# Four small squares for attention's running state, and 71 expert tiles per layer

## The edit

The number of tiles per layer falls from 72 to 71, which is the most that 8192 rows in 8 experts can need. The state keeps only the 32x32 square of each group of four heads: 32 columns in place of 128. Its product becomes four products of 32 rows and 32 columns of the array, and each product of keys and values becomes four of 32 array columns that stream 32 columns of values. The mask acts on 64 columns in place of 256. Since 71 is odd, two alternating buffers go by the tile's number in its layer.

```diff
-TILES = (HALVES * SEQ * TOP + E * P) // P
+TILES = (HALVES * SEQ * TOP + E * (P - 1)) // P
...
-FILL = (TILES + SPARE - FILL_AT) // FILL_ROWS
+FILL = -(-(TILES + SPARE - FILL_AT) // FILL_ROWS)
...
-        state = sb("state", [P, 2, C])
-        add = sb("add", [P, AG, C])
+        state = sb("state", [P, 2, HQ * HD])
+        add = sb("add", [P, AG, HQ * HD])
...
-                k2 = (base + k) % 2
+                k2 = k % 2
...
-                    dve.tensor_tensor(add[:], bank[7][:, 0:AT].rearrange("p (a c) -> p a c", a=AG),
-                                      const("block").unsqueeze(1).broadcast_to([P, AG, C]), ALU.mult
-                                      ).then_inc(s_add, 1)
+                    own = const("heads4").unsqueeze(1).unsqueeze(3).broadcast_to([P, AG, HQ, HD])
+                    dve.tensor_tensor(add[:].rearrange("p a (l d) -> p a l d", d=HD),
+                                      bank[7][:, 0:AG * HQ * HD].rearrange("p (a l d) -> p a l d", a=AG, d=HD), own,
+                                      ALU.mult).then_inc(s_add, 1)
...
-                    pe.matmul(bank[4][:, c * P:(c + 1) * P], state[:, c, :], rw[:, p, c, :], start=True, stop=False,
-                              skip_group_check=True)
+                    for q in range(QUADS):
+                        own = slice(32 * q, 32 * q + 32)
+                        pe.matmul(bank[4][own, c * P:(c + 1) * P], state[own, c, :], rw[own, p, c, :],
+                                  start=True, stop=False, skip_group_check=True)
...
-                            mm = pe.matmul(bank[7][:, a * C:(a + 1) * C], kw[:, p, a, :], v_own(p, a),
-                                           start=True, stop=True)
+                            for i in range(QUADS):
+                                mm = pe.matmul(bank[7][32 * i:32 * i + 32, a * HQ * HD:(a + 1) * HQ * HD],
+                                               kw[:, p, a, 32 * i:32 * i + 32], v_own(p, a)[:, i],
+                                               start=True, stop=True)
```

More of the change, by code:

```diff
@@ L344, in macaron @@
         zT = sb("zT", [P, AT])
-        slot_rows = [nc.dram_tensor(f"slot_rows{m}", ((TILES + SPARE) * P, RW), F32, kind="Internal").ap()
+        slot_rows = [nc.dram_tensor(f"slot_rows{m}", ((FILL_AT + FILL * FILL_ROWS) * P, RW), F32, kind="Internal").ap()
                      for m in range(2)]
```

## The program it belongs to

```python
x = x + 0.5 * ffn(layernorm(x))
x = x + attn(layernorm(x))
x = x + 0.5 * ffn(layernorm(x))

# ffn: t is the normalized input, comb the softmax of the two best experts
for e in range(8):
    g = t @ gate_proj[e].T
    u = t @ up_proj[e].T
    out = out + comb[:, e:e + 1] * ((silu(g) * u) @ down_proj[e].T)

# attn: r, k, v by head, in chunks; s is the running state, 8 x 8 for each head
def step(s, chunk):
    rr, kk, vv = chunk
    att = einsum('bhik,bhjk->bhij', rr, kk) * w_mat
    out = att @ vv + einsum('bhik,bhkv->bhiv', rr, s) * wb
    s_new = ws * s + einsum('bhjk,bhjv->bhkv', kk * wk, vv)
    return s_new, out
```

## The kernel as it stood

| | |
|---|---|
| time, median of 3 runs | 783.9 us (779.76 to 784.71) |
| profiled execution | 776.22 us, span 774.4 us |
| mean granted TensorE clock | 0.965 of full speed |
| TensorE matmul busy | 656.8 us, 85% |
| VectorE busy | 496.8 us, 64% |
| ScalarE busy | 380.3 us, 49% |
| GpSimd busy | 299.9 us, 39% |

### Profiler output for the unedited kernel

The page is one execution under the profiler, slowest core; times in us unless marked ns, Lnnn a source line. Parts: engine busy times, 40 slices in busy tenths (PEclk is TensorE's granted clock), DMA queues, the critical chain, the costliest instruction groups (busy, mean ns, idle before and its releaser), DMA issues.

```text
span 774.4 us, 19574 instructions
## 1 busy us (share of the span) xinstructions
PE 656.8 (85%) x5996; PEld 601.2 (78%) x5997; DVE 496.8 (64%) x1607; ACT 380.3 (49%) x798; POOL 299.9 (39%) x339
## 2 busy tenths in 40 slices
PE   0533999999999997999898797496889999999992
PEld 0522999999999996677676676374889999999992
DVE  3677667575333784788889878976486483333474
ACT  3554485643333434565757665263455653333330
POOL 1034661767753434800000000276137627753331
PEclk9999999999999999999999899599799999999996
DMA  9922866768887893100000000011668768887895
GB/s 307 381 104 69 251 190 209 227 202 256 260 256 239 250 317 97 56 2 1 3 2 1 2 2 1 12 52 49 198 205 263 233 208 255 264 255 240 281 322 171
DMA packets 120677, 129.51 MB, mean 167 GB/s; under 512 B 33552, under 2 KB 76688, under 8 KB 120464
## 3 DMA queue, kind: packets, MB, share of 16 engines
q1 hardware_dynamic: 99408, 103.62, 44.4%
q0 software_dynamic: 8704, 17.97, 6.4%
q10 hardware_dynamic: 12480, 6.87, 3.0%
HBM read 98.77 MB, written 29.64 MB: 166 GB/s over the span
## 4 chain that ended last, share of the span: by engine, by line
issue 30%; PE 16%; POOL 8%; DMA 2%; DVE 1%; SPq 0%; POOLq 0%; ACTq 0%; DVEq 0%
PE score_banks L1651 8%; PE bank L1666 5%; POOL slot_rows L586 4%; POOL y_rows L602 4%; PE bank L1651 2%; DMA Y<-y_rows 1%; PE score_banks L1639 1%; DMA y_rows<-ys,back 0%; DMA slot_rows<-n,slot 0%; DMA back<-slot_rows 0%; DVE bn L921 0%; PE bank L1565 0%; PE bank L1579 0%; DVE shared L1260 0%; DVE ys L1274 0%
## 5 line engine op out<-in xcount | busy, mean ns | idle before, releaser
L1651 PE MATMUL score_banks<-xsT,wst 128*128 128x128 f32 x1728 | 219.6, 278 | 0.0
L1651 PEld LDWEIGHTS score_banks<-xsT,wst 128*128 128x128 f32 x1728 | 208.0, 195 | 0.0
L602 POOL DMA_INDIRECT y_rows<-ys,back x144 | 143.0, 993 | 151.4 <-DVE ys L1274 127.2
L1666 PE MATMUL bank<-wd,shared 128*128 x1152 | 152.8, 276 | 5.5 <-DVE ys L1274 5.5
L746 ACT ACTIVATE xsT<-score_banks,cols 128x128 f32<-128x128 f32 x144 | 65.7, 456 | 185.3 <-PE score_banks L1639 182.6
L1666 PEld LDWEIGHTS bank<-wd,shared 128*128 128x128 f32 x1152 | 140.2, 192 | 6.6 <-issue 6.6
L586 POOL DMA_INDIRECT slot_rows<-n,slot x128 | 124.5, 973 | 40.5 <-issue 30.5
L753 ACT ACTIVATE shared<-score_banks 128x512 f32<-128x512 f32 x144 | 85.9, 596 | 54.1 <-PE score_banks L1651 54.0
L572 POOL COPY n<-ids 128x4 int32<-128x4 int32 (+1 forms) x28 | 5.6, 200 | 267.3 <-DVE slot L1154 196.8
L1260 DVE TENSOR_TENSOR shared<-shared,bank 128x512 f32<-128x512 f32 x72 | 49.4, 687 | 70.6 <-PE bank L1651 61.2
L1260 DVE TENSOR_TENSOR shared<-shared,score_banks 128x512 f32<-128x512 f32 x72 | 49.3, 685 | 65.6 <-PE score_banks L1651 50.0
(11 more groups left out here) (199 smaller groups left out, 943.4 us busy)
## 6 DMA issues: line engine op xcount, KB each, us to landing
wst<-in_wg SPq DMA_DIRECT2D x144, 256.0 KB
wst<-in_wu SPq DMA_DIRECT2D x144, 256.0 KB
slot_rows<-Y SPq DMA_DIRECT2D x18, 520.0 KB, 9.4
xs<-slot_rows SPq DMA_DIRECT2D x144, 64.0 KB
Y<-y_rows ACTq DMA_DIRECT2D x22, 256.0 KB, 5.4
Y<-y_rows SPq DMA_DIRECT2D x10, 256.0 KB, 3.4
back<-slot_rows SPq DMA_DIRECT2D x144, 1.0 KB
y_rows<-ys,back POOLq DMA_INDIRECT x144
```

Of the source, the lines that this page charges most:

```text
L602: pool.indirect_dma_start(y_rows, bass.IndirectOffsetOnAxis(back[:, n, 1:2].bitcast(I32), 0), ys[:, n % RING, :], None).then_inc(s_back[(b ...
L1651: mm = pe.matmul(bank[1 + 2 * m + k2][:, c * P:(c + 1) * P], wst[:, w4, m, c * P:(c + 1) * P], xsT[:, k2, :], start=True, stop=True)
L1666: mm = pe.matmul(bank[5][:, 0:C], hidT[:, 1 - k2, c * P:(c + 1) * P], wd[:, bass.ds(at + c * P, C)], start=(c == 0), stop=(c == CH - 1))
```

## On the chip

Run time went down by 1.1%.

| | before | after |
|---|---|---|
| time, median | 784.31 us (779.76 to 785.95, 4 runs) | 772.45 us (767.26 to 777.5, 4 runs) |
| ratio | | 0.9891, 95% interval 0.9844 to 0.9938 |
| profiled execution | 776.22 us, span 774.4 us | 770.98 us, span 769.1 us |

The ratio means 8.5 us less (1.09% of 784.31), with an interval of 4.9 to 12.2 us (0.6 to 1.6%). The kernel is faster, whether by over 1% is not settled, and 772.45 us lies in the forecast range. Single executions of one kernel are some 10 us apart, so the two profiles alone (5.2 us apart) do not size the parts.

What follows compares the result with a forecast made beforehand. The prediction took TensorE as the limit in both expert layers and nearly always busy in attention, where VectorE's savings would shorten TensorE's wait: 783.9 - 5.6 (tiles) - 3 (attention) = 775.3 us, expected 775 us, between 769 and 781.

Steps and rivals of the forecast that it cites:

- the tiles: Both expert layers: one tile fewer in each takes 2 x 2.78 = 5.6 us off TensorE, with nothing in its place.
- Attention's part: Attention steps: small squares leave TensorE about even and shorten VectorE's work, 3 us less over 16 steps.
- TensorE even: Attention's state and key-value products: four times as many instructions at a quarter of the price, so about no change.
- 0.2 us of VectorE's time in each of 16 steps: Attention: shorter mask and update save 0.3 us ahead of the second masking of scores; 0.2 us counted per step, 3 us.
- 26 ns each: Attention's 32 narrow products: price per instruction after the first one's latency; a full 128x128 instruction counts four times that.
- The way to slower: Attention's state products: 32-row products not side by side, 0.6 us more each, 19 us, about 797 us; slower by over 1%: 0.08.

## Afterwards

### Why the prediction was right

The time came out right because most of the gain is the tiles, whose mechanism and price hold. Attention's part came out near the forecast by luck: its terms were wrong, and they cancel.

**The tiles.** The forecast was that TensorE sets the pace of both expert layers, so that one tile fewer in each takes 2 x 2.78 = 5.6 us. That is the larger part of the gain: with the 71 tiles alone the kernel took 0.9937 of the time (0.9903 to 0.9971), 4.9 us less out of 8.5. With eight tiles more per layer than the changed kernel it took 816.47 us, 44.0 us more than 772.45, or 2.75 us for a tile. In the second layer nothing else limits for long stretches: TensorE ran for all 100 us between 600 and 700 us both before and after. In the first layer it has some waits for rows.

The one profile of each kernel hides this in the first layer: from the first to the last down product it has 216.0 us with 72 tiles and 216.0 us with 71. The timeline of the changed kernel shows where most of the tile went in that run (start us, length us, engine, line, operation, idle before and what ended it):

```profile
267.82 1.06 PE L1667 MATMUL bank<-wd,shared 128*128 x8
271.01 0.30 PE L1640 MATMUL score_banks<-consts,xs 128*128 128x128 f32 x1 [2.14 <-DMA back<-slot_rows]
271.15 3.33 PE L1652 MATMUL score_banks<-xsT,wst 128*128 128x128 f32 x16
```

TensorE waited 2.14 us for the rows of a tile, and the gate and up products behind that wait took 3.33 us, where other tiles take 1.95: behind the idle time the granted clock was 0.50 (the 1.2 GHz level) from 272 to 274 us, and 1.00 ahead of it. The kernel before had two waits at the same tiles, 0.51 and 1.18 us, and kept the full clock. Over the first layer TensorE waited 5.9 us for rows, against 4.2 before. Such waits differ from run to run: from the first to the last down product, in five profiles with 72 tiles the first layer had 216.0 to 219.6 us, 217.9 on average, and in two with 71 tiles 216.0 and 215.8. The second layer had 207.6 on average against 205.3 and 204.8.

**Attention: near the right sum, by luck, from wrong terms.** The forecast was 3 us; with the squares alone (attention changed, 72 tiles kept) the kernel took 0.9953 of the time (0.9923 to 0.9983), 3.7 us less. Its terms were: TensorE even, and 0.2 us of VectorE's time in each of 16 steps (of 0.3 us that it saw ahead of the masking of the scores; it gave no reason for the rest). The runs show three terms instead. They are read from one key-value mask to the next, first in a step without extra work, that is without work of the second expert layer, which takes 11.43 us in the kernel before.

First, the narrow products of keys and values are not even. The forecast took 26 ns each from narrow products that stream 128 columns; these stream 32. The first chunk of one step, kernel before:

```profile
347.32 0.59 PE L1694 MATMUL bank<-xT,ago 128*128 128x256 f32 x2
347.75 0.38 PE L1705 MATMUL bank<-rw,state 128*128 128x128 f32 x2
...
348.06 1.08 PE L1710 MATMUL bank<-shared,vz 128*32 128x128 f32 x32
...
349.07 0.71 PE L1766 MATMUL bank<-vz,kw 128*128 128x128 f32 x4
349.62 0.61 PE L1772 MATMUL bank<-consts,yrstd 128*128 128x128 f32 x4
350.16 1.14 PE L1687 MATMUL score_banks<-rx,kT 32*128 32x512 f32 x8
```

The same with the squares alone:

```profile
350.29 0.59 PE L1695 MATMUL bank<-xT,ago 128*128 128x256 f32 x2
350.82 0.42 PE L1708 MATMUL bank<-rw,state 32*32 32x128 f32 x8
...
351.17 1.08 PE L1713 MATMUL bank<-shared,vz 128*32 128x128 f32 x32
...
352.06 0.31 PE L1770 MATMUL bank<-vz,kw 128*32 128x32 f32 x16
352.30 0.71 PE L1777 MATMUL bank<-consts,yrstd 128*128 128x128 f32 x4
352.94 1.14 PE L1688 MATMUL score_banks<-rx,kT 32*128 32x512 f32 x8
```

From the start of the value products to the start of the scores TensorE needs 1.77 us in place of 2.10, 0.33 less. With these products alone made narrow, a step without extra work took 11.10 us in place of 11.43, just that.

Second, VectorE's shorter mask and update are worth 0.30 us in such a step and not 0.2: with them alone it took 11.12 or 11.13 us. They stand ahead of the second masking of scores, as forecast, for which TensorE waits. That wait, in the second chunk, is the last bracket of each row: the kernel before, then the short VectorE operations alone.

```profile
343.22 1.08 PE L1710 MATMUL bank<-shared,vz 128*32 128x128 f32 x32 [0.50 <-DVE shared L1394]
```

```profile
349.76 1.08 PE L1710 MATMUL bank<-shared,vz 128*32 128x128 f32 x32 [0.20 <-DVE shared L1394]
```

The two savings add because they lie on one path in series: VectorE's mask waits for the product right behind the key-value products (0.56 us before and 0.36 us after, in the step shown in the profile after), and VectorE's mask and update hold up TensorE's value products. With both savings, and the state product left as one wide product, the step took 10.80 us.

Third, the narrow state product costs: from the start of the last product ahead of it to the start of the value products it is 0.88 us in place of 0.74 (350.29 to 351.17, 347.32 to 348.06), and the step goes from 10.80 to 10.94 us. Of these 0.14 us, 0.10 lie ahead of its first instruction (0.53 us from the start before it, in place of 0.43). The Trainium skill, TensorEngine Tiling (Array Packing), Key Properties, says that a change of tiling mode drains TensorE; the 0.10 us fit that, though no run here shows a drain as such. In the second chunk of such a step it is hidden, since TensorE would otherwise wait there.

So a step without extra work lost 0.33 + 0.30 - 0.14 = 0.49 us (11.43 to 10.94), and the forecast's 0.2 was too small. But it counted all 16 steps, and those with work of the second expert layer differ in kind.

In three of them a product of that layer's normalization stands between the value products and the key-value products, and there the narrow key-value products save nothing: 13.05 us with or without them, 12.87 and 12.88, 12.25 and 12.26. One such step in the kernel before, then with the key-value products alone made narrow:

```profile
387.39 0.66 PE L1573 MATMUL bank<-consts,n 128*128 128x128 f32 x4
387.89 0.61 PE L1766 MATMUL bank<-vz,kw 128*128 128x128 f32 x4
388.34 0.61 PE L1772 MATMUL bank<-consts,yrstd 128*128 128x128 f32 x4
388.88 1.14 PE L1687 MATMUL score_banks<-rx,kT 32*128 32x512 f32 x8
```

```profile
392.42 0.65 PE L1573 MATMUL bank<-consts,n 128*128 128x128 f32 x4
393.00 0.33 PE L1767 MATMUL bank<-vz,kw 128*32 128x32 f32 x16
393.26 0.71 PE L1774 MATMUL bank<-consts,yrstd 128*128 128x128 f32 x4
393.90 1.14 PE L1687 MATMUL score_banks<-rx,kT 32*128 32x512 f32 x8
```

From the normalization's product to the scores it is 1.49 us before and 1.48 with the narrow ones: they start 0.08 us later behind the 128x128 product, hold TensorE 0.19 us less, and the product behind them holds it 0.10 us more. In a step without extra work they stand right behind the value products, which have the same tile shape, and start 0.12 us earlier than the wide ones. In the step of 12.25 us TensorE shows no wait at all, so VectorE's saving counts for nothing either, while the narrow state product costs in both chunks: the squares made that step 0.27 us longer (12.52).

Between 403 and 432 us two steps in a row have 12.87 and 15.26 us before and 12.86 and 15.26 with the squares. What VectorE saves is lost there because ScalarE holds the path. The kernel before, in the second of the two:

```profile
423.71 0.76 ACT L669 ACTIVATE n2T<-bank,cols 128x512 f32<-128x512 f32 x1
...
424.37 0.37 ACT L811 ACTIVATE sq<-bank 128x256 f32<-128x256 f32 x1
...
424.89 0.59 PE L1733 MATMUL bank<-consts,sq 128*128 128x16 f32 x4 [0.95 <-ACT sq L811]
```

The same with the squares alone:

```profile
425.11 0.76 ACT L669 ACTIVATE n2T<-bank,cols 128x512 f32<-128x512 f32 x1
425.77 0.37 ACT L811 ACTIVATE sq<-bank 128x256 f32<-128x256 f32 x1
...
426.29 0.59 PE L1736 MATMUL bank<-consts,sq 128*128 128x16 f32 x4 [1.10 <-ACT sq L811]
```

ScalarE does the square right behind the normalization's rows, and TensorE waits for it: what the squares save turns into a longer wait, 1.10 us in place of 0.95. What the narrow key-value products save in the step of 15.26 us is lost at the mask, which stands behind the second layer's normalization on VectorE and starts without idle time in front of it. The kernel before:

```profile
431.53 0.16 DVE L927 TENSOR_SCALAR var<-mv 128x4 f32<-128x4 f32 x1
431.66 0.42 DVE L1404 TENSOR_TENSOR add<-bank,consts 128x256 f32<-128x256 f32 x1
```

Over the nine steps that can be compared at full clock, the squares save 1.79 us of 119.22. That is 0.20 us a step, the forecast's number, but as a mean of steps between 0.49 us shorter and 0.27 us longer.

**The way to slower** that the prediction named, narrow products that do not run side by side, did not happen: eight of them hold TensorE 0.35 us until the next product starts, where two wide ones held it 0.31.

What stays open is the size of the squares' gain outside those nine steps: most of the other steps meet changes of the granted clock that differ between traces, and the timed interval of 1.3 to 6.0 us is wide. From the first mask to the last, the traces have 217.93 us before and 217.15 with the 71 tiles alone, against 215.75 with the squares alone and 215.60 with the whole change, 1.4 to 2.3 us less.

### What to carry to other kernels

Where one engine is busy without a gap, a unit of its work removed is worth its pace: read it as a count in a full stretch, and check it by adding units: eight more make a difference eight times as large as one fewer. A narrow product has to be priced by the columns that it streams as well as by its tile's width, and by the tile shapes of the products ahead of it and behind it. Where two engines wait for each other in turn, savings on both add up; but a saving repeated in every step must be read in each kind of step, since the ones with extra work may hang on a third engine, or put another product in between.

### What the runs showed of the hardware

Sixteen narrow key-value instructions (32 of the array's columns, 32 columns streamed) held TensorE 0.24 us until the next product's start, 15 ns each, while 32 narrow ones that stream 128 columns took 0.89 us, 28 ns each. Behind a product with 128x128 tiles the sixteen started 0.08 us later than wide ones did, and the eight instructions of a state product with 32x32 tiles 0.10 us later. VectorE's mask out of the products' bank took 0.42 us on 256 columns and 0.22 on 64; a line through the two gives about 1 ns per column on top of some 0.16 us, an estimate from two sizes.
